# Decoder layer on one core: head stacks transferred place by place, the next input row block loaded later, two orders on GpSimd and VectorE moved

## The chip, the cores and the metric

The kernel runs on one NeuronCore of a Trainium2 chip. The metric is device time in microseconds (us) of one execution; lower is better. "Before" is the tuned kernel that the change starts from.

## The reference

One decoder layer over 16 sequences of 256 rows with 512 columns, all in float32:

```
y  = layernorm(x) * ln_w + ln_b
q,k,v = y @ wq, y @ wk, y @ wv            # 16 heads of 32 columns
a  = softmax(q k^T / sqrt(32) + causal) v # per sequence and head
x1 = layernorm(x + (a @ wo + x))
q,k,v = x1 @ Wq^T, ctx @ Wk^T, ctx @ Wv^T # 32x32 weights, the same for every head
c  = softmax(where(mask == 0, -1e20, q k^T) / sqrt(512)) v
x2 = layernorm(x1 + (c @ Wo^T + bo))
out = layernorm(x2 + moe(x2))             # 8 experts, each takes its 512 best rows, gelu FFN 512-2048-512
```

## The kernel before

The program has two phases. `attention_phase` does everything up to x2, `expert_phase` does the experts; the change touches only the first.

The attention phase is a software pipeline over the batch index i, from -1 to 17. One iteration has two slots of 16 places p = 0 to 15: the slot "self" (causal attention of sequence i) and the slot "cross" (attention of sequence i-1 to its context). In the place p of a slot TensorE computes the scores of head p+2 (`scores`, L410, then the causal mask L414; in cross slots the mask is added by a matmul, L407), transposes the probabilities of head p (`transpose_probs`, L426) and runs a piece of other work of the iteration ("filler"): projections for sequence i+1 (L496, L508), output projections (L465), transposes (L473, L519), the router (L528). So the scores of heads 0 and 1 of a slot are computed in the places 14 and 15 of the slot before. After every fourth head the group's four outputs are computed (`weigh`, L442) and the reciprocals of the sums are spread (`spread_sums`, L451). VectorE takes row maxima (`row_max`, L643, L646, L647) and copies transposed probabilities (`copy_probs`, L655); ScalarE does the exponentials (L806) and some copies (L815, L821). GpSimd (POOL) widens the reciprocals (`widen`, L935), takes the root of the layer norms (`ln_root`, L927 and L929), and splits y and the context into two float32r parts (`split_y`, L944 and L946; context L991 and L993). Every engine runs its own list in program order; semaphores tie them.

Scores are matmuls with 128 contracted rows: a head's 32 columns are stacked four times, as high and low parts (q: high, low, high, low; k: high, high, low, low). A head h belongs to group h // 4 and has the place h % 4 in its group. The four copies are moved to their partitions by SBUF-to-SBUF transfers (`stack`, L339) from the sync engine's queue (SP): for q and for k 16 transfers of 128 KB each, four parts j times four places g, with the part in the outer loop. All 32 transfers of a slot count on one semaphore, and `scores` waits for all of them at head 0. A transfer of place g serves the heads g, g+4, g+8 and g+12. The self stacks of sequence i+1 are issued late in the cross slot: q after its second half has left its PSUM bank (`q1`, place 7), k after `k1` (place 11). The cross stacks are issued in the self slot, k after place 2, q after place 6.

SP's list in an iteration, in order: second half of the mask (L347); the load of x[i+1] into `xln` for the layer norm y (L352; it waits until the transposes `yt1` of the iteration before have read `xln`); the cross stacks; x[i] for the residual (L362; waits until GpSimd has made `x1res`); two stores of x2 (L367, L368); the router logits (L370); context and mask of the next sequence (L376, L378); the self stacks.

VectorE's statistics of y (`ln_stats`, L668 and L670) stand at the places 5 and 6 of the self slot, its application (`ln_apply`, L675) at place 7; x2 is added at 8 and 11, its statistics stand at 9 and 12, its application at 13. GpSimd's list in the self slot: widen group 0, root of y, widen group 1, first half of `split_y` (which waits for all cross stacks, as they read the tile that it overwrites), widen group 2, root of x2, second half of `split_y`, widen group 3. The iterations 3 to 14 are a hardware loop; the others are written out.

Of the kernel before, what the change touches and what calls it, by code (L numbers as in the profile page):

```python
# [21 lines left out]
P = 128  # L22
B = 16
# [25 lines left out]


FIRST, LAST = -1, B + 1
LOOP = (3, B - 1)


def within(i, lo, hi):
# [56 lines left out]
def has_use(i, name):  # L112
    return parts(i)[next(u[1] for u in FILLS if u[0] == name)]
# [52 lines left out]
def attention_phase(nc, io, x2_dram, acc_dram, logit_dram):  # L166
    ctx = ExitStack()
    with ctx:
# [3 lines left out]
        def sem(name):  # L172
            return ctx.enter_context(nc.semaphore(name))
# [64 lines left out]
        ld_xres = sem("ld_xres")  # L238
        ld_ctx = sem("ld_ctx")
        ld_mask = sem("ld_mask")  # L240
        stacked = {k: sem(f"stacked_{k}") for k in ("self", "cross")}
        stored_x2 = sem("stored_x2")
        stored_logits = sem("stored_logits")

# [37 lines left out]
        def steps(eng, body):  # L282
# [5 lines left out]
            for i in range(LOOP[1], LAST + 1):  # L288
                body(i)

        def careful(eng):
            return hold if eng is nc.sync or eng is nc.gpsimd else wait

# [6 lines left out]
        def was_emptied(eng, i, name):  # L300

            k, n = fill(i, name)
            careful(eng)(eng, emptied[k], n + 1)
# [8 lines left out]
        @block.sync  # L312
        def _(sp):
            for n, w in enumerate(("wq", "wk")):
                for k in range(2):
                    sp.dma_start(raws[2 * n + k], io[w][:, :, k * T:(k + 1) * T]).then_inc(ld_qk, 16)
            sp.dma_start(wv[:], io["wv"]).then_inc(ld_w, 16)
            sp.dma_start(wo["self"][:], io["wo"]).then_inc(ld_w, 16)
            sp.dma_start(wo["cross"][:], io["wox"]).then_inc(ld_w, 16)
            sp.dma_start(ws[:], io["ws"]).then_inc(ld_w, 16)  # L320
            sp.dma_start(lnwb[:], io["lnwb"]).then_inc(ld_w, 16)
            sp.dma_start(bo[:], io["bo"].partition_broadcast(P)).then_inc(ld_w, 16)
            sp.dma_start(bs[:], io["bs"].rearrange("(e a) -> e a", a=1)).then_inc(ld_w, 16)
            sp.wait_ge(consts_pool, 1)
            for n in range(3):
                for j in range(HG):
                    sp.dma_start(bdraw[HD * j:HD * (j + 1), n, HD * j:HD * (j + 1)],
                                 io["wx"][:, n, :]).then_inc(ld_w, 16)
            sp.wait_ge(wsplit, 4)

            def stack(kind, i, b):
                q = (qp if kind == "self" else xt, qs[kind], (0, 1, 0, 1))
                k = (kp, ks[kind], (0, 0, 1, 1))
                for (src, dst, order), last in ((q, "q1"), (k, "k1")) if kind == "self" else ((k, "kx1"), (q, "x1t1")):
                    was_emptied(sp, i, last[:-1] + "0")
                    was_emptied(sp, i, last)
                    for j, part in enumerate(order):
                        for g in range(HG):
                            sp.dma_start(  # L339
                                dst[HD * j:HD * (j + 1), g, :, :].bitcast(F32),  # L340
                                src[part][HD * g:HD * (g + 1), :, :].bitcast(F32)).then_inc(stacked[kind], 16)

            def body(i):
                have = parts(i)
                if have["prep"]:
                    hold(sp, mask_done, i * TT - 1)
                    sp.dma_start(maskraw[:, :], io["mask"][i - 1, P:T]).then_inc(ld_mask, 16)  # L347
                if have["qkv"]:
                    src = io["x"][i + 1].rearrange("(t p) d -> p t d", p=P)
                    if has_use(i - 1, "yt1"):  # L350
                        filled(sp, i - 1, "yt1")
                    sp.dma_start(xln[:, :, :], src).then_inc(ld_x, 16)  # L352
                if have["prep"]:
                    hold(sp, scored, heads_before(i, "self"))
                    stack("cross", i, i - 1)
                if have["wo"]:
                    src = io["x"][i].rearrange("(t p) d -> p t d", p=P)
                    if have["prep"]:
                        hold(sp, x1res_done, i)
                        filled(sp, i, "x1t0")  # L360
                        filled(sp, i, "x1t1")
                    sp.dma_start(x1[:, :, :], src).then_inc(ld_xres, 16)  # L362
                if have["post"]:
                    d1, d2, d3 = x2_dram[i - 2], acc_dram[i - 2], logit_dram[i - 2]
                    d1, d2 = (d.rearrange("(t p) d -> p t d", p=P) for d in (d1, d2))
                    hold(sp, done["x2"], (i - 1) * TT)
                    sp.dma_start(d1, x2[:, :, :]).then_inc(stored_x2, 16)  # L367
                    sp.dma_start(d2, x2[:, :, :]).then_inc(stored_x2, 16)  # L368
                    was_emptied(sp, i, "logit")
                    sp.dma_start(d3, logits).then_inc(stored_logits, 16)  # L370
                if have["wo"]:

                    s1, s2 = io["ctxt"][i], io["mask"][i, 0:P]
                    filled(sp, i, "vx1")
                    hold(sp, ctx_split, i)
                    sp.dma_start(ctxt[:, :, :], s1).then_inc(ld_ctx, 16)  # L376
                    hold(sp, mask_done, i * TT)
                    sp.dma_start(maskraw[:, :], s2).then_inc(ld_mask, 16)  # L378
                if have["qkv"]:
                    if have["self"]:  # L380
                        hold(sp, scored, heads_before(i, "self") + H)
                    stack("self", i, i + 1)

            steps(sp, body)
            sp.wait_ge(stored_x2, 2 * 16 * B)
            sp.wait_ge(stored_logits, 16 * B)
# [3 lines left out]
        def _(pe):  # L390
# [3 lines left out]

            def scores(i, kind, h):
                s = hb[h % HG]
                if h == 0:
                    b = i if kind == "self" else i - 1
                    pe.wait_ge(stacked[kind], (b + 1) * 2 * HG * HG * 16)
                    if kind == "cross":  # L400
                        pe.wait_ge(mask_done, (b + 1) * TT)
                four_back = (i, kind, h - HG) if h >= HG else at(i, kind, h - HG)
                if four_back:
                    act = on_act(*four_back[1:])
# [225 lines left out]
        def _(dve):  # L630
# [74 lines left out]
            def fill_first(i, p):  # L705
# [10 lines left out]
                    convert_mask(i, p // 4)  # L716
                if p in (5, 6) and have["prep"]:
                    low_pair(i, "x1t", p - 5, xt)
                if p in (5, 6) and have["qkv"]:
                    if p == 5:  # L720
                        dve.wait_ge(ld_x, 16 * (i + 2))
                    ln_stats("y", xln, i + 1, p - 5)
                if p == 7 and have["qkv"]:
                    ln_apply("y", xln, i + 1)
                if p in (8, 11) and have["post"]:
# [4 lines left out]
                        filled(dve, i - 1, "x2t0")  # L730
                        filled(dve, i - 1, "x2t1")
                    add_x2(i, t)
                if p in (9, 12) and have["post"]:
                    was_emptied(dve, i, f"wox{(p - 9) // 3}")
                    ln_stats("x2", x2, i - 2, (p - 9) // 3)
                if p == 13 and have["post"]:
                    ln_apply("x2", x2, i - 2)

# [38 lines left out]
        def _(act):  # L777
# [59 lines left out]
            def fill_first(i, p):  # L837
# [2 lines left out]
                    fuse_cross()  # L840
                if p in (1, 2) and have["prep"]:
                    if p == 1 and has_use(i - 1, "k1"):
                        act.wait_ge(stacked["self"], (i + 1 if within(i, 0, B) else B) * 2 * HG * HG * 16)
                    high_part(i, f"kx{p - 1}", pair(kp[0], p - 1))
                if p == 4 and has_use(i - 1, "v1"):
                    whole(i - 1, "v1", v["self"][:, 1, :], bank("v1")[:, :])
# [20 lines left out]
            def fill_second(i, p):  # L867
# [13 lines left out]
                                         bias=bs[:, 0:1]).then_inc(frees("logit"), 1)  # L881
                if p in (4, 7) and have["qkv"]:
                    if p == 4 and not have["prep"] and i >= 0:
                        act.wait_ge(stacked["self"], (i + 1) * 2 * HG * HG * 16)
                    high_part(i, f"q{(p - 4) // 3}", pair(qp[0], (p - 4) // 3))
                if p in (9, 11) and have["qkv"]:
                    if p == 9 and have["prep"]:
                        act.wait_ge(stacked["cross"], i * 2 * HG * HG * 16)
                    high_part(i, f"k{(p - 9) // 2}", pair(kp[0], (p - 9) // 2))

            def slot(i, kind, filler):
# [18 lines left out]
        def _(pool):  # L910
# [28 lines left out]
            def split_y(i, k):  # L939

                if k == 0 and have_prep(i):
                    hold(pool, stacked["cross"], i * 2 * HG * HG * 16)
                was_emptied(pool, i, f"yt{k}")
                nc.gpsimd.tensor_copy(xt[0][:, 2 * k:2 * k + 2, :], xtf[:, 2 * k:2 * k + 2, :]).then_inc(y_high, 1)  # L944
                hold(pool, y_high, (i + 1) * 2 + k + 1)
# [6 lines left out]
            def body(i):  # L952
# [8 lines left out]
                    ln_root("y", i + 1)  # L961
                if have["self"]:
                    widen(i, "self", 1)
                if have["qkv"]:
                    split_y(i, 0)
                if have["self"]:
                    widen(i, "self", 2)
                if have["post"]:
                    ln_root("x2", i - 2)
                if have["qkv"]:  # L970
                    split_y(i, 1)
                if have["self"]:
                    widen(i, "self", 3)
# [12 lines left out]
                if have["wo"]:  # L986
                    hold(pool, ld_ctx, 16 * (i + 1))
                    filled(pool, i, "k1")
                    if have["prep"] and not have["qkv"]:
                        hold(pool, stacked["cross"], i * 2 * HG * HG * 16)  # L990
                    nc.gpsimd.tensor_copy(xt[0][:, :, :], ctxt[:, :, :]).then_inc(ctx_high, 1)  # L991
                    hold(pool, ctx_high, i + 1)
                    nc.gpsimd.tensor_tensor(xt[1][:, :, :], ctxt[:, :, :], xt[0][:, :, :].bitcast(F32),  # L993
# [682 lines left out]
```

## Time and profile before

| | |
|---|---|
| median of 3 runs | 2382.31 us (2375.94 to 2384.47) |
| the profiled execution's own time | 2381.87 us |
| its span in the profile | 2380.1 us |
| busy: TensorE matmul, weight load, VectorE, ScalarE, GpSimd | 2062.6, 1535.1, 1273.0, 1087.5, 372.6 us |
| mean granted TensorE clock | 0.935 of full |

The span runs from the first to the last instruction; 1.8 us of the execution lie outside it. The attention phase takes the first 1500 us or so. A wait in the tables is idle time of an engine just before an instruction, put down to what released it. A busy TensorE is modelled and is not TensorE at its peak.

### The profile page before, as it was taken

To read this page: it belongs to the slowest core of one execution; us is meant where nothing else is said; L and a number is where in the kernel's file an instruction comes from. 1 tells how busy PE (TensorE), PEld (TensorE's weight loads), DVE (VectorE), ACT (ScalarE), POOL (GpSimd) and SP (SyncE) were. 2 spreads that over 40 slices of the span, in tenths; PEclk is the share of its full clock that TensorE was granted. 3 is DMA by queue.
4 is the path that set the end of the run, shared out by engine and by line. 5 is a ranking of instruction groups with operands and counts; after the bars stand their busy time and mean duration, and the time that the engine had idled before them with its cause. 6 is when DMAs were issued, how large, how long until landed. Compare 5 with 4: busy or idle time off the path is not lost. (4 is left out here: it accounts for less than half of the span.)

```text
span 2380.1 us, 41913 instructions
## 1 busy us (share of the span) xinstructions
PE 2062.6 (87%) x13221; PEld 1535.1 (64%) x13311; DVE 1273.0 (53%) x2790; ACT 1087.5 (46%) x3081; POOL 372.6 (16%) x476
## 2 busy tenths in 40 slices
PE   3778898898898898898898897329999999999996
PEld 2556666666666665665665664128887887878885
DVE  1355566566466466565565565464435444444466
ACT  2454554555465465464465464103444434444442
POOL 1111211211211211211211211010101101011033
PEclk9989999999999999999999998659999999999998
DMA  5355546446446446446446443212424333244275
GB/s 155 96 125 135 128 120 140 120 119 147 113 119 151 109 119 152 108 121 151 108 124 147 109 111 91 96 53 72 146 89 128 101 132 93 87 130 143 88 228 183
DMA packets 103945, 290.98 MB, mean 122 GB/s; under 512 B 22088, under 2 KB 28616, under 8 KB 95304
## 3 DMA queue, kind: packets, MB, share of 16 engines
q1 hardware_dynamic: 96648, 272.32, 41.7%
q0 software_dynamic: 7232, 17.83, 2.8%
q8 instruction: 36, 0.59, 0.1%
q14 instruction: 29, 0.24, 0.0%
HBM read 122.16 MB, written 33.69 MB: 65 GB/s over the span
## 5 line engine op out<-in xcount | busy, mean ns | idle before, releaser
L806 ACT ACTIVATE pr<-head,nmax 128x256 f32<-128x256 f32 (+1 forms) x1024 | 452.6, 456 | 205.6 <-DVE nmax L647 170.8
L426 PE MATMUL head<-ident,pr 128*128 128x128 f32 x1792 | 296.0, 284 | 41.4 <-ACT pr L806 41.3
L655 DVE COPY pt<-head 128x512 f32<-128x512 f32 (+1 forms) x320 | 202.2, 632 | 143.8 <-PE outT L442 141.1
L410 PE MATMUL head<-ks_self,qs_self 128*128 128x256 f32 x512 | 173.7, 422 | 121.3 <-DMA ks_self<-kp_lo 108.9
L1537 ACT ACTIVATE h<-h,b1t 128x512 f32<-128x512 f32 x128 | 88.1, 688 | 403.2 <-PE h L1284 400.5
L1424 DVE TENSOR_TENSOR h_lo<-h,h_hi 128x512 fp32r<-128x512 f32 x128 | 88.8, 693 | 331.1 <-ACT h_hi L1541 331.1
L410 PEld LDWEIGHTS head<-ks_self,qs_self 128*128 128x128 f32 x512 | 92.4, 202 | 235.5 <-issue 151.1
L426 PEld LDWEIGHTS head<-ident,pr 128*128 128x128 f32 x1792 | 208.7, 145 | 54.5 <-ACT pr L806 53.1
L643 DVE TENSOR_REDUCE nmax<-head 128x2 f32<-128x512 f32 x256 | 175.2, 684 | 117.5 <-PE head L410 116.8
L806 ACT ACTIVATION_READ_ACCUMULATOR pr<-head,nmax 128x1 f32 x1024 | 216.1, 211 | 0.0
L1254 PE MATMUL y<-w_hi,h_hi 128*128 128x512 f32 x512 | 205.6, 402 | 0.5
L1284 PE MATMUL h<-fxt_hi,w_hi 128*128 128x512 f32 x512 | 201.1, 393 | 1.4 <-DVE fxt_lo L1413 1.4
L1284 PE MATMUL h<-fxt_lo,w_hi 128*128 128x512 f32 x512 | 200.2, 391 | 0.0
L1284 PE MATMUL h<-fxt_hi,w_lo 128*128 128x512 f32 x512 | 200.1, 391 | 0.0
L1254 PE MATMUL y<-w_hi,h_lo 128*128 128x512 f32 x512 | 199.8, 390 | 0.0
L1254 PE MATMUL y<-w_lo,h_hi 128*128 128x512 f32 x512 | 199.5, 390 | 0.0
L935 POOL COPY rspread<-rinv 128x256 f32<-128x256 f32 x128 | 51.2, 400 | 789.0 <-DVE rinv L659 789.0
L821 ACT COPY rsb<-outT 128x256 f32<-128x256 f32 x128 | 47.8, 373 | 267.5 <-PE outT L451 266.9
L646 DVE TENSOR_REDUCE nmax<-head 128x1 f32<-128x128 f32 x256 | 72.8, 285 | 174.7 <-PE head L414 174.5
L410 PE MATMUL head<-ks_cross,qs_cross 128*128 128x256 f32 x512 | 152.9, 381 | 14.5 <-DMA qs_cross<-xt_lo 14.5
L465 PE MATMUL fill<-wo,ot_self 128*128 128x512 f32 x256 | 143.9, 682 | 0.0
L815 ACT COPY pt<-head 128x384 f32<-128x384 f32 (+1 forms) x192 | 99.9, 520 | 79.7 <-PE head L426 77.0
(225 smaller groups left out, 4301.8 us busy)
## 6 DMA issues: line engine op xcount, KB each, us to landing
w1raw<-in_w SPq DMA_DIRECT2D x32, 1024.0 KB, 5.7
w2raw<-in_w SPq DMA_DIRECT2D x32, 1024.0 KB, 4.9
qs_self<-qp_hi SPq DMA_DIRECT2D x128, 128.0 KB, 2.4
qs_self<-qp_lo SPq DMA_DIRECT2D x128, 128.0 KB, 2.4
ks_self<-kp_hi SPq DMA_DIRECT2D x128, 128.0 KB, 2.4
ks_self<-kp_lo SPq DMA_DIRECT2D x128, 128.0 KB, 2.4
ks_cross<-kp_hi SPq DMA_DIRECT2D x128, 128.0 KB, 2.4
ks_cross<-kp_lo SPq DMA_DIRECT2D x128, 128.0 KB, 2.4
```

The costliest lines, as they stand in the source:

```text
L410: last = nc.tensor.matmul(s[:, t * T:(t + 1) * T], qs[kind][:, h % HG, h // HG, t * P:(t + 1) * P], ks[kind][:, h % HG, h // HG, :], start ...
L426: last = nc.tensor.transpose(hb[h % HG][:, col:col + P], pr[h % 2][:, t * T + k * P:t * T + (k + 1) * P], ident[:])
L465: last = nc.tensor.matmul(ps[:, :], ot[kind][:, c, t * P:(t + 1) * P], w[:, c, :], start=c == 0, stop=c == C - 1)
L643: last = nc.vector.tensor_reduce(nmax[:, h, :], s[:, :].rearrange("p (t k) -> p t k", t=TT), AX.X, ALU.max, negate=True)
L646: nc.vector.tensor_reduce(nmax[:, h, 0:1], s[:, 0:P], AX.X, ALU.max, negate=True)
L655: nc.vector.tensor_copy(pt[h % HG][:, 0:w], hb[h % HG][:, 0:w]).then_inc(copied[False], 1)
L806: last = nc.scalar.activation(pr[h % 2][:, t * T:t * T + w], hb[h % HG][:, t * T:t * T + w], ACT.Exp, bias=nmax[:, h, t:t + 1], accum_out= ...
L815: nc.scalar.copy(pt[h % HG][:, 0:w], hb[h % HG][:, 0:w]).then_inc(copied[True], 1)
L1254: last = nc.tensor.matmul(yp[s][:, :], hp[k][a][:, s * P:(s + 1) * P], w2[g % 2][x][:, m, :], start=f == 0 and n == 0, stop=f == FC - 1 an ...
L1284: last = nc.tensor.matmul(hps[k][:, :], w1[g % 2][a][:, c, m * P:(m + 1) * P], xt[x][:, c, :], start=c == 0 and n == 0, stop=c == C - 1 an ...
L1424: nc.vector.tensor_tensor(hp[f % 2][1][:], h[:, :], hp[f % 2][0][:].bitcast(F32), ALU.subtract).then_inc(h_split, 1)
L1537: nc.scalar.activation(h[:, :], hps[f % 2][:, :], ACT.Gelu_apprx_tanh, bias=b1t[:, e, f:f + 1]).then_inc(gelu, 1)
```

## The change

The four transfers of one place g are issued together, place by place, and each place has its own semaphore. `scores` waits at each of the heads 0 to 3 for its own place's eight transfers (4 of q, 4 of k). Where ScalarE or GpSimd overwrite tiles that the stacks read, they wait for all four semaphores (`all_stacked`). SP loads `xln` for the iteration after next's start (x[i+2]) behind the cross stacks of iteration i, as soon as `yt1` of i is transposed; x[0] is loaded ahead of the pipeline. VectorE's statistics of y move to the places 3 and 4, the second statistics of x2 from 12 to 11. GpSimd takes the root of x2 before widening group 2, and both halves of `split_y` after it. The hardware loop ends one iteration earlier. The mask matmul of the cross slot is as before.

```diff
-LOOP = (3, B - 1)
+LOOP = (3, B - 2)
...
-        stacked = {k: sem(f"stacked_{k}") for k in ("self", "cross")}
+        stacked = {k: [sem(f"stacked_{k}{g}") for g in range(HG)] for k in ("self", "cross")}
...
+        def all_stacked(eng, kind, batches):
+            for g in range(HG):
+                careful(eng)(eng, stacked[kind][g], batches * 2 * HG * 16)
...
             sp.wait_ge(wsplit, 4)
+            sp.dma_start(xln[:, :, :], io["x"][0].rearrange("(t p) d -> p t d", p=P)).then_inc(ld_x, 16)
...
-                    for j, part in enumerate(order):
-                        for g in range(HG):
+                    for g in range(HG):
+                        for j, part in enumerate(order):
                             sp.dma_start(
                                 dst[HD * j:HD * (j + 1), g, :, :].bitcast(F32),
-                                src[part][HD * g:HD * (g + 1), :, :].bitcast(F32)).then_inc(stacked[kind], 16)
+                                src[part][HD * g:HD * (g + 1), :, :].bitcast(F32)).then_inc(stacked[kind][g], 16)
...
-                if have["qkv"]:
-                    src = io["x"][i + 1].rearrange("(t p) d -> p t d", p=P)
-                    if has_use(i - 1, "yt1"):
-                        filled(sp, i - 1, "yt1")
-                    sp.dma_start(xln[:, :, :], src).then_inc(ld_x, 16)
                 if have["prep"]:
                     hold(sp, scored, heads_before(i, "self"))
                     stack("cross", i, i - 1)
+                if has_use(i + 1, "yt1"):
+                    src = io["x"][i + 2].rearrange("(t p) d -> p t d", p=P)
+                    filled(sp, i, "yt1")
+                    sp.dma_start(xln[:, :, :], src).then_inc(ld_x, 16)
...
-                if h == 0:
-                    b = i if kind == "self" else i - 1
-                    pe.wait_ge(stacked[kind], (b + 1) * 2 * HG * HG * 16)
-                    if kind == "cross":
-                        pe.wait_ge(mask_done, (b + 1) * TT)
+                b = i if kind == "self" else i - 1
+                if h < HG:
+                    pe.wait_ge(stacked[kind][h], (b + 1) * 2 * HG * 16)
+                if h == 0 and kind == "cross":
+                    pe.wait_ge(mask_done, (b + 1) * TT)
...
-                if p in (5, 6) and have["qkv"]:
-                    if p == 5:
+                if p in (3, 4) and have["qkv"]:
+                    if p == 3:
                         dve.wait_ge(ld_x, 16 * (i + 2))
-                    ln_stats("y", xln, i + 1, p - 5)
+                    ln_stats("y", xln, i + 1, p - 3)
...
-                if p in (9, 12) and have["post"]:
-                    was_emptied(dve, i, f"wox{(p - 9) // 3}")
-                    ln_stats("x2", x2, i - 2, (p - 9) // 3)
+                if p in (9, 11) and have["post"]:
+                    was_emptied(dve, i, f"wox{(p - 9) // 2}")
+                    ln_stats("x2", x2, i - 2, (p - 9) // 2)
...
                 if have["self"]:
                     widen(i, "self", 1)
+                if have["post"]:
+                    ln_root("x2", i - 2)
+                if have["self"]:
+                    widen(i, "self", 2)
                 if have["qkv"]:
                     split_y(i, 0)
-                if have["self"]:
-                    widen(i, "self", 2)
-                if have["post"]:
-                    ln_root("x2", i - 2)
-                if have["qkv"]:
                     split_y(i, 1)
```

The single waits `act.wait_ge(stacked[...])` and `hold(pool, stacked["cross"], ...)` become `all_stacked(...)` at the same five places.

## Rows read from the trace of the kernel before

**Rows 1.** The page: busy us, share of the span, instructions, of each engine.

```profile
PE 2062.6 (87%) x13221; PEld 1535.1 (64%) x13311; DVE 1273.0 (53%) x2790; ACT 1087.5 (46%) x3081; POOL 372.6 (16%) x476
```

**Rows 2.** Waits in 130 to 1370 us: engine, line, releaser: total us, times, longest.

```profile
PEld head L410 <- issue: 148.0, 291, 7.0
...
PE head L410 <- DMA ks_self<-kp_lo: 77.2, 14, 6.5
...
PE head L426 <- ACT pr L806: 35.4, 42, 2.3
...
PE head L410 <- DVE pt L655: 11.1, 14, 1.5
```

**Rows 3.** TensorE in order of time, 728 to 790 us: start, us, instruction, [idle before].

```profile
729.88 1.88 PE L465 MATMUL fill<-wo,ot_self 128*128 128x512 f32 x4
737.04 0.79 PE L410 MATMUL head<-ks_self,qs_self 128*128 128x256 f32 x2 [5.28 <-DMA ks_self<-kp_lo]
...
747.43 0.51 PE L410 MATMUL head<-ks_self,qs_self 128*128 128x256 f32 x2
...
771.38 0.60 PE L473 MATMUL fill<-ident,xln 128*128 128x128 f32 x4
...
782.08 0.55 PE L426 MATMUL head<-ident,pr 128*128 128x128 f32 x3 [1.95 <-ACT pr L806]
...
787.57 0.37 PE L496 MATMUL fill<-xt_hi,wq_hi 128*128 128x256 f32 x1
```

**Rows 4.** SP's DMA queue in order of time, 712 to 790 us.

```profile
714.57 2.44 SPq L339 DMA_DIRECT2D qs_self<-qp_hi  x4
...
725.11 4.95 SPq L339 DMA_DIRECT2D ks_self<-kp_hi  x8
730.11 5.04 SPq L339 DMA_DIRECT2D ks_self<-kp_lo  x8
...
770.24 2.50 SPq L339 DMA_DIRECT2D qs_cross<-xt_lo  x4
786.43 0.39 SPq L362 DMA_DIRECT2D x<-in_x  x1
```

**Rows 5.** The page, DMA issues: count, KB each, median us from issue to landing.

```profile
ks_self<-kp_hi SPq DMA_DIRECT2D x128, 128.0 KB, 2.4
```

**Rows 6.** Stretches: us, busy PE, PEld, DVE, ACT, POOL, granted clock, DMA share, GB/s.

```profile
737.00:742.00 5.00, 4.96 (x15) 3.32 (x15) 2.52 (x6) 2.10 (x9) 0.00 (x0) 0.50 0.00 0
...
427.80:431.80 4.00, 3.58 (x36) 2.82 (x38) 2.37 (x7) 3.70 (x14) 2.35 (x3) 1.00 0.00 0
516.50:520.50 4.00, 4.00 (x30) 2.63 (x28) 0.97 (x3) 2.31 (x9) 2.89 (x3) 0.57 0.00 0
1314.80:1318.80 4.00, 4.00 (x30) 3.08 (x32) 1.57 (x4) 2.90 (x11) 2.90 (x3) 0.61 0.00 0
```

**Rows 7.** VectorE in order of time, 762 to 782 us.

```profile
763.27 0.99 DVE L675 TENSOR_SCALAR xln<-xln,mv_y,rstd_y 128x512 f32<-128x512 f32 x2
...
778.31 2.23 DVE L675 TENSOR_SCALAR x<-x,mv_x,rstd_x 128x512 f32<-128x512 f32 x2 [2.50 <-POOL rstd_x L929]
780.47 0.28 DVE L646 TENSOR_REDUCE nmax<-head 128x1 f32<-128x128 f32 x1
```

**Rows 8.** GpSimd in order of time, 762 to 782 us.

```profile
774.79 0.62 POOL L944 CAST xt_hi<-xtf 128x512 fp32r<-128x512 f32 x1 [9.37 <-DMA qs_cross<-xt_lo]
...
777.59 0.69 POOL L929 TENSOR_TENSOR rstd_x<-vare_x,half 128x2 f32<-128x2 f32 x1
...
778.99 1.28 POOL L946 TENSOR_TENSOR xt_lo<-xtf,xt_hi 128x512 fp32r<-128x512 f32 x1
```

**Rows 9.** Groups of instructions of the whole span: busy, mean ns, idle before.

```profile
L668 DVE BATCH_NORM_STATS2 stats_y<-xln 128x6 f32<-128x512 f32 x32 | 21.9, 683 | 3.8 <-DMA xln<-in_x 3.8
```

**Rows 10.** Waits of the whole span: total us, times, longest.

```profile
PE head L410 <- DMA ks_self<-kp_lo: 108.9, 16, 17.9
...
PE head L410 <- DMA qs_cross<-xt_lo: 14.5, 2, 11.1
```

More of the change, by code:

```diff
@@ L842, in fill_first @@
                     if p == 1 and has_use(i - 1, "k1"):
-                        act.wait_ge(stacked["self"], (i + 1 if within(i, 0, B) else B) * 2 * HG * HG * 16)
+                        all_stacked(act, "self", i + 1 if within(i, 0, B) else B)
                     high_part(i, f"kx{p - 1}", pair(kp[0], p - 1))
@@ L883, in fill_second @@
                     if p == 4 and not have["prep"] and i >= 0:
-                        act.wait_ge(stacked["self"], (i + 1) * 2 * HG * HG * 16)
+                        all_stacked(act, "self", i + 1)
                     high_part(i, f"q{(p - 4) // 3}", pair(qp[0], (p - 4) // 3))
@@ L887, in fill_second @@
                     if p == 9 and have["prep"]:
-                        act.wait_ge(stacked["cross"], i * 2 * HG * HG * 16)
+                        all_stacked(act, "cross", i)
                     high_part(i, f"k{(p - 9) // 2}", pair(kp[0], (p - 9) // 2))
@@ L941, in split_y @@
                 if k == 0 and have_prep(i):
-                    hold(pool, stacked["cross"], i * 2 * HG * HG * 16)
+                    all_stacked(pool, "cross", i)
                 was_emptied(pool, i, f"yt{k}")
@@ L989, in body @@
                     if have["prep"] and not have["qkv"]:
-                        hold(pool, stacked["cross"], i * 2 * HG * HG * 16)
+                        all_stacked(pool, "cross", i)
                     nc.gpsimd.tensor_copy(xt[0][:, :, :], ctxt[:, :, :]).then_inc(ctx_high, 1)
```

## The prediction

> **What bounds the kernel now.** The table by engine shows TensorE busy for 87% of the span and every other engine far below [rows 1]. So I read TensorE's own waits next, over the 1240 us in which the attention pipeline runs steadily [rows 2]. Its matmuls wait in three places worth naming: the first scores of a self slot on the transfers of its k stack, 77.2 us in 14 waits, one per iteration; transposes on ScalarE's exponentials, 35.4 us in 42 waits; scores on VectorE's copies, 11.1 us in 14. What TensorE waits for there, the phase waits for: its list is in order and nearly full.
>
> The timeline of one such place shows the first wait whole [rows 3]. The filler of place 13 starts at 729.88 and takes 1.88, so TensorE is ready at 731.76; head 0's scores start at 737.04. SP's queue says why [rows 4]: the q stack starts at 714.57, the k stack at 725.11 as soon as k has left its bank, and its 16 transfers go out one after the other until 735.15: 10.04 us, 0.63 us each. A transfer lands 2.4 us after its issue [rows 5], so the last is there at about 735.15 - 0.6 + 2.4 = 736.95. Head 0 needs only a quarter of them.
>
> The clock table adds a second cost [rows 6]: behind that idle time TensorE works from 737 to 742 at a granted clock of 0.50, its lower level of 1.2 GHz, so 5 us hold 2.5 us of full-speed work. The same happens in place 15 of the self slot: TensorE idles 1.95 us for an exponential before 782.08 [rows 3], and from iteration 5 to 14 a stretch of 4 us there runs at 0.57 to 0.61 of full clock (first and last of ten shown), where iteration 4 still has 1.00 [rows 6].
>
> That second wait starts on GpSimd. It reaches the first half of `split_y` and idles 9.37 us for the cross stacks, and the root of x2 comes behind it, from 777.59 to 778.28 [rows 8]. VectorE stands 2.50 us at x2's normalisation for that root, then takes 2.23 us for the pair of instructions, and takes the row maximum that the exponential needs only at 780.47 [rows 7].
>
> **The change part by part.** *Place order, a semaphore per place (self).* Nothing is removed: 32 transfers per stack as before. Head 0 now waits for the first four k transfers: 725.11 + 3 x 0.63 + 2.4 = 729.4, before 731.76. The next places land 2.5 us apart: 731.9, 734.4, 736.95. At full clock head 3 follows head 0 by 747.43 - 737.04 - 2.5 = 7.9 us [rows 3, 6], about 2.6 us per place, so heads 1 to 3 are wanted at 734.4, 737.0 and 739.7. Each place is some 2.5 us ahead of its head. The wait of 77.2 us goes, and with it 14 x 2.5 = 35 us of half-speed work. Against that I set 0.5 us per iteration, 7 us, for VectorE and ScalarE, which now get no pause there (my estimate between 0 and the 0.8 us that a copy costs TensorE once per iteration [rows 2]). Sum: 77 + 35 - 7 = 105 us.
>
> *The same at both ends of the pipeline.* The two other self waits are 108.9 - 77.2 = 31.7 us, 17.9 and 13.8; the cross stacks cost 11.1 and 3.4 [rows 10]. Twelve transfers less in front of head 0 are 12 x 0.63 = 7.5 us, but head 3 still waits for the last transfer, so only work that lies between the heads can be pulled forward. The 13.8 wait has a full slot's filler behind it: 7.5. The 17.9 and the 11.1 have little: 3 and 4.5, each between 0 and 7.5. The 3.4 goes. Sum: 18 us.
>
> *Root of x2 ahead of group 2, both halves of `split_y` behind it; second x2 statistics one place earlier.* The root then runs in GpSimd's 9.37 us of idle time, and VectorE's 2.50 us wait goes. GpSimd's two halves now run back to back from about 775, each 0.62 + 1.28 [rows 8], so until about 779; VectorE's normalisation, ready at 778.31 - 2.50 = 775.81, still falls beside them. Beside them it took 2.23 us, the like pair on y with GpSimd idle 0.99 [rows 7]; I keep 2.23. The row maximum starts at 778.0 instead of 780.47, 2.4 us earlier, against a TensorE wait of 1.95. So the wait goes, just. Per iteration from 2 to 14 that is 10 x 1.95 + 3 x 2.3 = 26 us (the longest, 2.3, for the early three [rows 2]) and 10 x 1.7 = 17 us of clock (4 us at 0.57); less 4 us because the margin is thin: 39 us.
>
> The Trainium skill (SBUF — State Buffer, section "SBUF: two separate sides") says that GpSimd and a two-port VectorE instruction take one port pair in turn, each for a whole instruction. The 2.23 beside 0.99 agrees. By that rule each of the two normalisations could wait for a GpSimd instruction of 1.28 us, which leaves the sum near nothing here; this is the first rival.
>
> `split_y` ends where it did, about 780.3 at the latest; the projections that read it start at 787.57 before [rows 3] and some 3.7 us sooner after, so 3.6 us are free. Group 2's widening comes earlier, not later.
>
> *x loaded behind the cross stacks.* VectorE waited for this load 3.8 us in the whole run [rows 9], so it is worth 0 to 3.8; I take 0. SP now waits for `yt1` (at 771.38 [rows 3]) behind the cross stacks, which end at 772.74. Queued behind it are x for the residual, the stores, context, mask and the self stacks; the first of them stood until 786.43 anyway, for `x1res` [rows 4]. That 13.7 us covers it; without it each us of delay would reach the self stacks. The y statistics cost VectorE 0.7 us per half plus a small aggregate two places earlier; the copy that TensorE waits for at that place is ahead of them in VectorE's list, so nothing.
>
> *More waits.* TensorE gets six more per iteration, each on a count that the loop computes. Weight loads stand 148.0 / 291 = 0.5 us on issue ahead of scores [rows 2], matmuls not at all, so I take 0 (a wait that is already true; the scores have such a wait now); if each cost 0.5 on the path it would be 6 x 15 x 0.5 = 45 us. ScalarE waits four times instead of once at two places, with TensorE behind only through the exponentials; GpSimd's three extra fall into its 9.37. One written-out iteration more: the longest boundary wait, 6.5 [rows 2], and the usual 5.28 [rows 3] differ by 1.2, which bounds it. The mask matmul does not change.
>
> **Sum.** 105 + 18 + 39 = 162 us from the profiled execution's 2381.9 (span 2380.1 and 1.8 around it): 2220 us. That execution stands 0.4 under the median of 2382.3.
>
> **The rivals.**
> 1. *The wait in place 15 stays.* GpSimd's halves lie over the normalisation, both of its instructions wait, the second until 779.2. Then the row maximum comes at about 779.8, 0.7 earlier than before: 13 x 0.7 = 9 us instead of 39, and 2250 us. For it: the thin margin. Against: 2.23 us was already paid beside one half.
> 2. *A new bound at the slot's start.* ScalarE and VectorE used the 5.3 us pause and the slow stretch to catch up; at full speed TensorE meets them instead, and half of the 105 comes back as waits on exponentials and copies: 2272 us. For it: VectorE's list is dense in the places 0 to 4. Against: both are about half busy [rows 1].
> 3. *Slower: transfers in place order take longer.* Four in a row now read the same 32 partitions, where before four in a row wrote the same 32. If one took 1.06 us instead of 0.63, the 32 from 714.57 would end at 714.57 + 33.9 + 1.8 = 750.3, head 3 would lose 2.9 us against 747.43, and 14 x 2.9 would eat the 39: no gain. At 1.25 us, the double, they end at 756.4: 14 x 9.0 - 39 = 87 us slower, 2469 us. Against: before, too, each transfer had one block on either side. The Trainium skill (same page, section "Door 1: The DMA port swizzle") says that the rate goes by the ports that a transfer's partitions reach, 8 of 16 for a block of 32, and that both orders have; its 218 GB/s are 0.60 us by an estimate, beside 0.63.
> 4. *It does not do what it says.* Were transfers not landing in order, head 0 would still wait for nearly all: only the 39 remain, 2343 us. Against: each lands 2.4 us after its own issue with up to 15 behind it [rows 5].
>
> **How the numbers follow.** Forecast 0.62 (own range 2203 to 2238: 18 us of set-asides and unknown ends given back, or as much lost), rival 1 0.15, rival 2 0.14, rival 4 0.03, rival 3 0.03, no change 0.03. One measurement tells about 0.5% from nothing. Faster 0.94, same 0.03, slower 0.03. The range goes from 2200 to 2265: it holds the forecast, rival 1, nearly half of rival 2 (which reaches from some 25 us up), and the 45 us of the unknown waits.
>
> **What would show it.** Right: in 130 to 1370 us the wait on k transfers falls from 77 to under 10 us; the granted clock at the self slot's start is 1.00; VectorE no longer waits for the root of x2 and the wait on exponentials falls below 12 us; one iteration is some 10 us shorter. Wrong: heads 1 to 3 waiting on their own semaphores, stacks of more than 10 us, TensorE's waits on ScalarE or VectorE above 60 us, or `split_y` late for the projections.

## The result and the profile after

The changed kernel takes 2197.87 us in the median of 4 runs (2194.22 to 2198.17), against 2383.39 before: a ratio of 0.9224, 95% interval 0.9203 to 0.9246, faster by 185.5 us. The forecast was 162 us and a range down to 2200, so the time lies 2.1 us below the range. Direction and mechanisms are as forecast; sizes are not.

The first line of the page shows 60.7 us less busy TensorE with the same 13221 matmuls (some of them no longer run at the lower clock). Below it, TensorE's largest waits, then GpSimd's wait for the cross stacks and the weight loads' issue, all in 130 to 1270 us (engine, line, releaser: total us, times, longest). This reaches 78 us further than 130 to 1370 before, into the last cross slot; the stretch that answers to it ends at 1192.

```profile
PE 2001.9 (91%) x13221; PEld 1505.8 (69%) x13311; DVE 1267.6 (58%) x2790; ACT 1087.3 (50%) x3081; POOL 375.1 (17%) x476
```

```profile
PEld head L415 <- issue: 81.6, 333, 0.4
...
POOL xt_hi L949 <- DMA qs_cross<-xt_lo: 24.6, 14, 6.9
...
PE head L431 <- ACT pr L811: 11.8, 35, 1.5
PE head L415 <- DVE pt L660: 11.1, 15, 0.7
...
PE head L415 <- DMA qs_cross<-xt_lo: 3.5, 1, 3.5
```

The 77.2 us for the self stacks [rows 2] are no longer in this list at all. The exponentials fell from 35.4 to 11.8 (9.4 up to 1192 us), and VectorE's copies are as before (10.3 up to 1192 us, for 11.1). Weight loads wait less on issue (81.6 for 148.0), with six more semaphore waits per iteration. The row of before mixed two things: twelve of its 291 waits stood 6.1 to 7.0 us each at the start of a self slot, 74.2 us together, and the median of all was 0.24 us, as it is now. So the 0.5 us that the prediction took from it was no price of an issue.

The 3.5 is the tail's, where it was 11.1 [rows 10]. It is not all that is left there: the mask's matmul comes ahead of the scores in a cross slot, and two heads behind head 0 wait for their transfers at that line, just behind the window (whole span):

```profile
PE head L412 <- DMA qs_cross<-xt_lo: 3.4, 2, 2.2
```

So TensorE still waits 6.9 of the 11.1 us.

Self slot in a steady iteration, TensorE in order of time (start, us, instruction, idle before in brackets): the transposes of place 15 and the first projection behind them, then the filler of place 13 of the cross slot and head 0's scores.

```profile
683.11 0.49 PE L431 MATMUL head<-ident,pr 128*128 128x128 f32 x3
...
687.04 0.36 PE L501 MATMUL fill<-xt_hi,wq_hi 128*128 128x256 f32 x1
...
718.11 1.88 PE L470 MATMUL fill<-wo,ot_self 128*128 128x512 f32 x4
719.42 0.80 PE L415 MATMUL head<-ks_self,qs_self 128*128 128x256 f32 x2
```

Neither place has a bracket any more [rows 3]. The last two lines show something that the rows of before hid. The scores start 1.31 us after the filler's start, 0.57 before its modelled end at 719.99. Before, they started 737.04 - 729.88 = 7.16 us after it. So the transfers delayed them by 7.16 - 1.31 = 5.85 us, though the bracket, counted from the modelled end, read 5.28.

SP's queue shows the k stack in place order (start, us, and how many transfers the line joins).

```profile
713.34 1.14 SPq L345 DMA_DIRECT2D ks_self<-kp_hi  x2
...
722.16 1.22 SPq L345 DMA_DIRECT2D ks_self<-kp_lo  x2
```

From 713.34 to 723.38 are 10.04 us for 16 transfers, 0.63 each, exactly as before [rows 4]; the page's median from issue to landing is 2.4 us again [rows 5]. TensorE's clock is 1.00 in the two stretches that were slow [rows 6] (us, busy PE, PEld, DVE, ACT, POOL, granted clock, DMA share, GB/s).

```profile
683.00:687.00 4.00, 4.00 (x42) 3.26 (x42) 2.06 (x4) 3.69 (x13) 2.75 (x3) 1.00 0.00 0
719.40:724.40 5.00, 5.00 (x27) 3.24 (x26) 4.04 (x11) 2.52 (x12) 0.00 (x0) 1.00 0.91 206
```

GpSimd and VectorE around x2's normalisation, in order of time [rows 7, 8]. GpSimd waits 0.94 us for the cross stacks here, where it waited 9.37.

```profile
676.24 0.69 POOL L934 TENSOR_TENSOR rstd_x<-vare_x,half 128x2 f32<-128x2 f32 x1
...
678.21 0.61 POOL L949 CAST xt_hi<-xtf 128x512 fp32r<-128x512 f32 x1 [0.94 <-DMA qs_cross<-xt_lo]
678.97 1.57 POOL L951 TENSOR_TENSOR xt_lo<-xtf,xt_hi 128x512 fp32r<-128x512 f32 x1
680.48 0.81 POOL L949 CAST xt_hi<-xtf 128x512 fp32r<-128x512 f32 x1
681.43 1.27 POOL L951 TENSOR_TENSOR xt_lo<-xtf,xt_hi 128x512 fp32r<-128x512 f32 x1
```

```profile
678.87 1.95 DVE L680 TENSOR_SCALAR x<-x,mv_x,rstd_x 128x512 f32<-128x512 f32 x2
680.74 0.28 DVE L651 TENSOR_REDUCE nmax<-head 128x1 f32<-128x128 f32 x1
```

The root ends at 676.93 and VectorE takes the pair at 678.87 without a bracket; the row maximum is 2.37 us ahead of TensorE's transposes (683.11 - 680.74), where before it was 1.61 ahead (782.08 - 780.47). `split_y` ends at 682.70, 4.3 us ahead of the projections at 687.04.

Not every iteration is like this one. In the thirteen from 2 to 14 the pair takes 1.0 us three times, 1.95 three times and 2.34 to 2.39 seven times, as GpSimd's two halves fall beside it. One of the seven, VectorE and then TensorE's transposes of place 15:

```profile
755.74 2.37 DVE L680 TENSOR_SCALAR x<-x,mv_x,rstd_x 128x512 f32<-128x512 f32 x2
758.03 0.28 DVE L651 TENSOR_REDUCE nmax<-head 128x1 f32<-128x128 f32 x1
```

```profile
759.97 0.49 PE L431 MATMUL head<-ident,pr 128*128 128x128 f32 x3
```

Here the row maximum is 1.94 us ahead, 0.3 more than the 1.61 of before, when the transposes waited for it. They wait in none of the thirteen.

**Where the 187.9 us came from.** The profiled pair has spans of 2380.1 and 2192.2. I cut both at three points: the first scores of self slot 2 at 206.07 and 181.42, those of self slot 15 at 1358.27 and 1180.56, and the load of the router logits that opens the expert phase at 1509.88 and 1321.60. So the start gained 24.65 us; the thirteen iterations 2 to 14 gained 1152.20 - 999.14 = 153.06, 11.8 each; the tail gained 151.61 - 141.04 = 10.57. The expert phase lost 0.4. A steady iteration fell from 88.75 to 76.86. The distances between successive scores say where (before, after, us):

| place | before | after | gain | forecast |
|---|---|---|---|---|
| last cross head to self head 0 | 8.01 | 2.17 | 5.84 | 5.5 |
| self heads 0 to 2 (clock) | 7.49 | 5.26 | 2.23 | 2.5, less the 0.5 set aside |
| two gaps at place 15 (wait, clock) | 7.24 | 3.59 | 3.65 | 3.0 |
| self heads 3 to 12 | 20.53 | 20.39 | 0.14 | 0 |
| sum | | | 11.86 | 10.5 |

### The profile page after: what moved, and what is told of

It reads as the page before. It is cut to its first block and busy times, and to the rows that moved or that the text cites. A ratio compares the mean times of both kernels' runs of the same rounds, so it can differ in the third digit from the quotient of the medians.

```text
span 2192.2 us, 41762 instructions
## 1 busy us (share of the span) xinstructions
PE 2001.9 (91%) x13221; PEld 1505.8 (69%) x13311; DVE 1267.6 (58%) x2790; ACT 1087.3 (50%) x3081; POOL 375.1 (17%) x476
## 5 line engine op out<-in xcount | busy, mean ns | idle before, releaser
L431 PE MATMUL head<-ident,pr 128*128 128x128 f32 x1792 | 284.5, 276 | 16.2 <-ACT pr L811 16.1
L431 PEld LDWEIGHTS head<-ident,pr 128*128 128x128 f32 x1792 | 200.8, 141 | 27.1 <-ACT pr L811 24.8
L415 PE MATMUL head<-ks_self,qs_self 128*128 128x256 f32 x512 | 173.6, 421 | 31.6 <-DMA ks_self<-kp_lo 20.6
L513 PE MATMUL fill<-wv,xtf 128*128 128x512 f32 x256 | 131.5, 597 | 0.0
L470 PE MATMUL fill<-wox,ot_cross 128*128 128x512 f32 x256 | 125.3, 598 | 0.9 <-DVE ot_cross L670 0.9
```

The costliest lines, as they stand in the source:

```text
L415: last = nc.tensor.matmul(s[:, t * T:(t + 1) * T], qs[kind][:, h % HG, h // HG, t * P:(t + 1) * P], ks[kind][:, h % HG, h // HG, :], start ...
L431: last = nc.tensor.transpose(hb[h % HG][:, col:col + P], pr[h % 2][:, t * T + k * P:t * T + (k + 1) * P], ident[:])
L470: last = nc.tensor.matmul(ps[:, :], ot[kind][:, c, t * P:(t + 1) * P], w[:, c, :], start=c == 0, stop=c == C - 1)
L513: last = nc.tensor.matmul(ps[:, :], xtf[:, c, t * P:(t + 1) * P], wv[:, c, :], start=c == 0, stop=c == C - 1)
```

## The experiments

The theory (A in the expectations): the forecast's two mechanisms carry everything, and their terms were priced too low. Its rivals: parts that I priced at nothing carry the surplus (B), or the bracketed idle time is the whole delay and nothing of a wait hides behind the modelled end (C). Runs e1 to e4 shared a chip with 7 runs of the kernel before (median 2381.0), e5 to e8 another one with 9 (median 2378.94).

**e1: place order and semaphores alone.** Before, with these hunks of the change (the four semaphores and `all_stacked` belong to them and are not shown) and nothing else:

```diff
-                    for j, part in enumerate(order):
-                        for g in range(HG):
+                    for g in range(HG):
+                        for j, part in enumerate(order):
...
-src[part][HD * g:HD * (g + 1), :, :].bitcast(F32)).then_inc(stacked[kind], 16)
+src[part][HD * g:HD * (g + 1), :, :].bitcast(F32)).then_inc(stacked[kind][g], 16)
...
+                if h < HG:
+                    pe.wait_ge(stacked[kind][h], (b + 1) * 2 * HG * 16)
```

> Before plus the place order and its semaphores alone; x, the y and x2 statistics and GpSimd's order stay as before. Theory A (the terms of my sum were too small: a wait costs TensorE its idle row, the slow clock behind it, and about 0.56 us that the idle row hides, and nothing takes its place): one iteration is 8.07 us shorter (5.84 by the wait, 2.23 by the clock), 13 x 8.07 = 105 us between the self slots of i = 2 and 15, and 23 us at the start and 10 at the end: about 2245 us. Theory B (the sum was right and the missing 25 us come from the x load, the statistics or parts working together): 105 + 18 = 123 us, 2260 us, 7.5 us per iteration, and the wait in place 15 of about 1.95 us stays.

2243.08 us (2240.88 to 2245.96), ratio 0.9421 (0.9404 to 0.9439): 137.9 us gained. The slot's start is as in the full change, gaps of 2.17, 2.74 and 2.53. The wait in place 15 stays, as it must, with 29.6 us in 200 to 1180:

```profile
PE head L431 <- ACT pr L811: 29.6, 38, 2.2
PE head L415 <- DVE pt L660: 9.6, 13, 0.7
```

**e2: GpSimd's order and the x2 statistics alone.**

```diff
-                if p in (9, 12) and have["post"]:
+                if p in (9, 11) and have["post"]:
...
+                if have["post"]:
+                    ln_root("x2", i - 2)
+                if have["self"]:
+                    widen(i, "self", 2)
                 if have["qkv"]:
                     split_y(i, 0)
-                if have["self"]:
-                    widen(i, "self", 2)
-                if have["post"]:
-                    ln_root("x2", i - 2)
-                if have["qkv"]:
                     split_y(i, 1)
```

> Before plus GpSimd's new order (root of x2 ahead of group 2, both halves of split_y behind it) and the earlier x2 statistics alone. Theory A: 3.66 us per iteration from i = 2 to 14 (1.95 idle and 1.70 by the clock), 48 us: 2335 us. Theory B: 39 us, 2343 us. The boundary wait of 5.28 us stays in both.

2332.81 us (2327.77 to 2336.91), ratio 0.9803 (0.978 to 0.9827): 48.2 gained (41 to 52 by the interval), where I had priced this part at 39. TensorE's waits in 200 to 1180 show which one is left:

```profile
PE head L410 <- DMA ks_self<-kp_lo: 65.3, 12, 6.6
PE head L410 <- DVE pt L655: 8.9, 12, 0.7
PE head L426 <- ACT pr L806: 6.0, 24, 0.3
```

The waits on exponentials above 0.3 us are gone and the start of the slot keeps its 65.3. The two parts add up: 137.9 + 48.2 = 186.1, for 185.5 of the whole change.

**e3: the full change without the rest.** x is loaded where it was, the y statistics stand at places 5 and 6, the loop ends where it did (the hunks that move the load are not shown).

```diff
-LOOP = (3, B - 2)
+LOOP = (3, B - 1)
...
-                if p in (3, 4) and have["qkv"]:
+                if p in (5, 6) and have["qkv"]:
```

> The changed kernel with the x load, the y statistics and the hardware loop as before. Theory A: as the changed kernel less some 2 us at the start, where x[0] is loaded sooner: 2200 us. Theory B: the 25 us that my sum did not have are missing: 2220 us.

2198.69 us (2197.27 to 2200.65), ratio 0.9237 (0.9221 to 0.9253). B falls: no 20 us are in these parts. The trace shows 0.15 us per iteration in them (77.02 for 76.87; self heads 3 to 12 take 20.54 again), some 2 us in thirteen iterations, which the times can't tell from nothing; which of the three parts gives it is not shown.

**e4, e5, e6: head 0's transfers fourth, third, second.** The full change, with the places of the self stacks in another order, so that head 0's last transfer is number 16, 12 or 8 of its 16 instead of number 4. This sets the length of the wait and leaves the number of transfers and the cross stacks alone.

```diff
-                    for g in range(HG):
+                    for g in (1, 2, 3, 0) if kind == "self" else range(HG):   # e4
+                    for g in (1, 2, 0, 3) if kind == "self" else range(HG):   # e5
+                    for g in (1, 0, 2, 3) if kind == "self" else range(HG):   # e6
```

> The changed kernel with the self stacks sent in the order of the places 1, 2, 3, 0, so that head 0 waits for the last transfer as before and heads 1 to 3 don't wait. Theory A: the boundary wait is back with 5.3 us of idle, half clock behind it, and an iteration of 76.9 + 8.1 = 85.0 us: 2198 + 14 x 8.1 + 10 at the start = 2321 us. Theory B: 7.5 us per iteration, 2198 + 105 + 10 = 2313 us. If the semaphores or the place order as such saved time (and not the wait of head 0), it stays near 2198 us.

> The changed kernel with the self stacks sent in the order of the places 1, 2, 0, 3: head 0 waits for the third group of four, 2.5 us less than for the last. Theory A (the true wait is the idle row and 0.56 us that the matmul before still overlaps, plus the clock): an idle row of 2.8, an iteration of 76.9 + 2.8 + 0.56 = 80.2 us if the clock stays up and up to 82.4 if it falls: 2198 + 14 x 3.3 = 2245 to 2280 us. Theory C (the idle row is the whole wait, and the 0.56 lies elsewhere): the idle row is 3.3, with the same iteration.

> The changed kernel with the self stacks sent in the order 1, 0, 2, 3: head 0's place lands about 0.8 us after TensorE could start on it. Theory A: an iteration is 0.8 us longer, while the idle row shows only 0.2 us: 2198 + 15 x 0.8 = 2210 us. Theory C: the idle row shows the whole 0.8 us. The clock stays up in both.

**e7: the old order, a semaphore per place.** The full change with the two loops of `stack` swapped back. Head 0 then waits for number 13 of the k transfers.

```diff
-                    for g in range(HG):
-                        for j, part in enumerate(order):
+                    for j, part in enumerate(order):
+                        for g in range(HG):
```

> The changed kernel with the transfers in the old order, part by part, and the semaphores per place kept: head 0 waits for the thirteenth k transfer instead of the fourth, about 1.9 us less than for the sixteenth. Theory A: a true wait of 4.0 us, an idle row of 3.4, and an iteration of 80.9 us with the clock up, 83 with it down: 2198 + 14 x 4.0 to 6.2 = 2254 to 2285 us, so of the 8.1 us per iteration the semaphores alone give 2 to 4 and the order gives the rest. If the semaphores did it, it stays near 2198.

TensorE's waits for the self stacks in 200 to 1180 us, of e4, e5, e6 and e7 in turn (total, times, longest):

```profile
PE head L415 <- DMA ks_self<-kp_lo: 65.5, 12, 6.4
```

```profile
PE head L415 <- DMA ks_self<-kp_lo: 34.5, 12, 3.8
```

```profile
PE head L415 <- DMA ks_self<-kp_lo: 4.5, 12, 1.1
```

```profile
PE head L415 <- DMA ks_self<-kp_lo: 38.5, 11, 4.2
```

The four runs and the full change, per steady iteration. The start delay is the gap ahead of head 0 less 2.17; the estimate for it is 713.34 + 0.63 x (n - 1) + 2.4 - 719.42 us, with n the number of head 0's last k transfer and all times from the rows above:

| kernel | n | time, us (lowest to highest) | ratio (interval) | estimate | start delay | idle in the row | iteration |
|---|---|---|---|---|---|---|---|
| changed | 4 | 2197.87 (2194.22 to 2198.17) | 0.9224 (0.9203 to 0.9246) | -1.8 | 0 | 0 | 76.86 |
| e6 | 8 | 2206.36 (2206.1 to 2209.8) | 0.9276 (0.9252 to 0.9301) | 0.7 | 0.9 | 0.3 | 77.43 |
| e5 | 12 | 2265.66 (2264.35 to 2266.27) | 0.952 (0.9495 to 0.9545) | 3.3 | 3.3 | 2.7 | 81.5 |
| e7 | 13 | 2279.33 (2276.7 to 2283.12) | 0.9584 (0.9558 to 0.961) | 3.9 | 3.9 | 3.4 | 81.9 |
| e4 | 16 | 2323.96 (2323.18 to 2327.03) | 0.9764 (0.9747 to 0.9781) | 5.8 | 5.8 | 5.3 | 85.3 |

The delay follows the landing of one transfer. By the estimate the changed kernel has 1.8 us to spare. The idle row is always some 0.57 short of the delay, so C falls. In e6 the filler of place 13 and head 0's scores show the same at a short wait:

```profile
650.47 1.88 PE L470 MATMUL fill<-wo,ot_self 128*128 128x512 f32 x4
652.62 0.49 PE L415 MATMUL head<-ks_self,qs_self 128*128 128x256 f32 x2 [0.26 <-DMA ks_self<-kp_lo]
```

The scores start 2.15 us after the filler, 0.84 later than the 1.31 above, and the bracket holds 0.26. But the next gap is 2.44 instead of 2.74, so 0.30 is regained behind the wait and an iteration loses 0.57. A wait that ends with the clock up therefore costs the row plus about 0.27; e5 has two iterations of 79.87 with the clock up, 3.0 over 76.86 for a row of 2.72. What regains the 0.30 is not shown.

e4 gains 57.0 us on its chip where the whole change gains 185.5: 128 us sit in the order of four groups of transfers. e7 against e4 shows that semaphores alone, with the old order, move head 0 from number 16 to number 13 and win a third of the delay (5.8 to 3.9); the order wins the rest.

**e8: x1's normalisation one place later.** The full change, to see what the largest wait left in an iteration is worth (0.74 us, scores on VectorE's copy):

```diff
-                if p == 2 and has_use(i - 1, "wo1"):
+                if p == 3 and has_use(i - 1, "wo1"):
```

> The changed kernel with x1's normalisation on VectorE moved from place 2 to place 3, behind the probability copy of head 2 that TensorE waits for 0.74 us once per iteration. If that wait is VectorE's list order, an iteration is about 0.7 us shorter: 2198 - 15 x 0.7 = 2187 us. If x1 then comes late for its transposes in place 4, it stays at 2198.

2192.98 us (2190.43 to 2194.63), ratio 0.9212 (0.9191 to 0.9233). The wait on the copy is gone from the list of 200 to 1180 us, and small ones on exponentials take part of its place (10.0 us in 38, where the changed kernel has 6.2 in 25):

```profile
PE head L431 <- ACT pr L811: 10.0, 38, 0.3
```

An iteration takes 76.71 for 76.86, 0.15 and not 0.7. It is the lowest median of all, but its interval overlaps that of the changed kernel, so a gain is not shown.

## Why the prediction was wrong

**What held.** Transfers land one by one, 0.63 apart and 2.4 after issue, in place order too, so head 0 waits for a quarter of them, and in the steady slots heads 1 to 3 find theirs (not in the first two self slots and the last cross slot, point 5). The clock behind the wait comes back. The root of x2 in GpSimd's idle time removes VectorE's wait and TensorE's. `split_y` is in time. The register waits cost nothing that the weight loads' row shows.

**What failed: the size of the terms of the sum.** By the profiled pair 187.9 us were gained for 162.4 forecast (24.65 for 18.0 at the start, which has one boundary of 7.5 in it; 153.1 for 136.5 in thirteen iterations; 10.6 for 7.9 in the tail; -0.4 for the expert phase). The 25.5 us are:

1. *"Against that I set 0.5 us per iteration, 7 us, for VectorE and ScalarE"* and *"less 4 us because the margin is thin"*: 6.5 + 4 = 10.5 us in the thirteen iterations that nothing in the trace collects. VectorE and ScalarE did not need the pause: TensorE's waits on them are 11.1 and 11.8 us in the whole stretch, the first as before and the second a third of it, over a stretch that is 78 us longer. The margin was thin: in seven of the thirteen iterations x2's pair took more than the 2.23 kept, and the row maximum had 0.3 us to spare. But it held in all of them, by so little that some luck is in it, and the wait fell away whole: a thin margin that holds costs nothing. These were guesses with a sign, not rows.
2. *The wait and the clock in place 15*, priced at 10 x 1.95 + 3 x 2.3 and 10 x 1.7 = 43 before the set-aside, 3.3 per iteration; the gaps gave 3.65, 4.5 us in all. Its wait too was longer than its bracket (3.39 - 1.22 = 2.17 for 1.95).
3. *"TensorE is ready at 731.76"*: it was ready at 729.88 + 1.31 = 731.19. The row of 5.28 was 5.84 us of delay. Nearly all of that came off again behind it (the gaps gave back 2.23, not 2.5; e5 and e6 regain 0.30 behind a wait), so it is worth only 1 us.
4. *The load of x, the y statistics and the loop's end, priced at nothing*: 0.15 per iteration together, 2 us (e3).
5. *The ends*: 24.65 + 10.6 for 18.0 + 7.9, 9.3 us. The first self wait gave up 7.65 of its 17.92, and the heads behind it wait 1.61 and 0.88, so 5.2 for my 3. The second gave up 7.59 of its 13.78, and head 3 waits 1.63 there, so 6.0 for my 7.5. In the last cross slot 11.1 became 6.9, so 4.3 for my 4.5, and the wait of 3.4 is gone: the tail's terms held. Its 10.6 hold 2.2 of clock behind the boundary of slot 15, which the forecast of 7.9 leaves to the start; so the start has nearly all of the 9.3. The rest is not pinned down: the start differs by some 4 us among kernels with the same start (self slot 2 at 181.42 in the changed kernel and at 185.65 in e8), and the profiled run of the changed kernel was the lowest of its four, 3.7 under the median.

Points 1 to 5 come to 10.5 + 4.5 + 1 + 2 + 9.3 = 27.3; the difference to 25.5 is mostly the iterations 2 to 4 of before, whose waits and clock differ from the steady ones, and the expert phase. The range repeated the fault: its low end, 2200, gave back some 20 us of set-asides and unknown ends, and nothing for the terms of points 2 to 4.

**The rivals.** Rival 1 (the wait in place 15 stays): refuted by the rows above, the transposes start without a wait. The cost that it names is real. The pair takes 1.95 at 678.87 and 2.37 at 755.74 where the like pair on y took 0.99, and GpSimd's subtraction beside the first takes 1.57 where the next takes 1.27. The Trainium skill (SBUF — State Buffer, section "SBUF: two separate sides") has GpSimd and a two-port VectorE instruction take one port pair in turn, each for a whole instruction. The trace agrees, as the pair's two instructions show at 678.87 and at 755.74 (shortest, median and longest in ns, starts):

```profile
L680 DVE TENSOR_SCALAR x<-x,mv_x,rstd_x x2: 536/1016/1495, 678.9 to 679.3; 128x512 f32<-128x512 f32 x2
```

```profile
L680 DVE TENSOR_SCALAR x<-x,mv_x,rstd_x x2: 830/1227/1624, 755.7 to 757.3; 128x512 f32<-128x512 f32 x2
```

At 678.87 only the second is long, 1.50 us, and ends 0.28 after GpSimd's subtraction (680.82 and 680.54). At 755.74 both are, 1.62 and 0.83. So in seven of thirteen iterations both wait, as the rival has it; but the second waits for the shorter cast, and the pair ends after 2.4 us where the rival's took 4.0 (775.81 to 779.8).

Rival 2 (a new bound at the slot's start): refuted, e1 has the start at 2.74 and 2.53 and no new wait there, and none is in the list of after. Rival 3 (transfers in place order take longer): refuted, 10.04 us for 16 in either order. The Trainium skill (same page, section "Door 1: The DMA port swizzle") puts the rate down to the ports that a block of partitions reaches, the same in both orders; the 0.63 in both agrees. Rival 4 (it does not do what it says): refuted by the table of n above.

**What is left.** Over the whole span TensorE waits 20.6 us for the self stacks where it waited 108.9 [rows 10], all of it in the first two slots; the cross stacks' 14.5 became 6.9.

```profile
PE head L415 <- DMA ks_self<-kp_lo: 20.6, 5, 10.3
```

## What to carry to other kernels

When a burst of transfers on one queue feeds work that needs it piece by piece, order it by who needs it first and give each piece its own semaphore: the delay is then the landing of the piece, n x the spacing plus the latency, and can be worked out ahead to 0.2 us. Read a wait on a busy TensorE by the distance between starts, before and after a like pair without the wait; the idle time in a row is counted from a modelled end and was 0.2 to 0.6 us short here. Do not subtract a round number for a fear that no row shows: put it in the range, on both sides.

## What the runs showed of the hardware

The clock behind a short wait is not the same each time. In e1, place 15 has much the same wait (2.0 to 2.1 us) in each of the iterations 4 to 14, and the clock falls behind it in five (5, 7, 9, 12, 14) and stays up in six. Two neighbours, the transposes with their wait and the clock of the 4 us behind them:

```profile
554.03 0.55 PE L431 MATMUL head<-ident,pr 128*128 128x128 f32 x3 [2.01 <-ACT pr L811]
...
633.37 0.55 PE L431 MATMUL head<-ident,pr 128*128 128x128 f32 x3 [2.07 <-ACT pr L811]
```

```profile
554.00:558.00 4.00, 3.97 (x40) 3.21 (x41) 2.38 (x5) 3.69 (x13) 2.74 (x3) 1.00 0.00 0
633.40:637.40 4.00, 4.00 (x26) 3.13 (x30) 1.76 (x4) 3.10 (x11) 2.79 (x3) 0.65 0.00 0
```

In e5 the clock falls behind a wait of 2.7 us (3.5 to 3.8 in the first three) in 11 of 13 iterations; it stays up in the other two, as at 683.43 below (then an iteration takes 79.87 instead of 81.5). In e4 and before, it falls behind 5.2 to 6.5 us in all 13; in e6, behind 0.2 to 1.1 us, in none.

```profile
520.40:525.40 5.00, 5.00 (x20) 3.13 (x21) 2.52 (x6) 2.10 (x9) 0.00 (x0) 0.66 0.34 78
...
683.40:688.40 5.00, 4.96 (x26) 3.21 (x27) 3.87 (x11) 2.81 (x12) 0.00 (x0) 1.00 0.36 79
```

So a wait of 2 us in e1 was worth 2.3 us in one iteration and 3.8 in the next with nothing else changed, and taking it away is worth more than its row by an amount that only the clock's rows tell.
